# One plain block moved behind the Strassen pairs of a graph layer, with its sums and buffers rearranged

**Trace summary.** The page is one execution under the profiler, slowest core; times in us unless marked ns, Lnnn a source line. Parts: engine busy times, 40 slices in busy tenths (PEclk is TensorE's granted clock), DMA queues, the critical chain, the costliest instruction groups (busy, mean ns, idle before and its releaser), DMA issues. The chain is left out here.

```text
span 513.2 us, 7699 instructions
## 1 busy us (share of the span) xinstructions
PE 499.2 (97%) x2955; PEld 306.6 (60%) x2955; DVE 443.6 (86%) x631; ACT 224.1 (44%) x383; POOL 139.1 (27%) x187
## 2 busy tenths in 40 slices
PE   7999999999999999999999999999999999999991
PEld 7788657465554444444444444444446888888881
DVE  5898788987797889879879888857999999999985
ACT  4688767897483134333333324322234314224222
POOL 2654000535235716400000000000213324624611
PEclk9999999999999999999999999999999999999997
DMA  8910544939589853423233323213011101021023
GB/s 293 402 44 1 189 180 128 342 109 296 214 163 270 327 163 125 148 98 122 90 116 99 107 91 116 85 39 123 22 39 65 43 22 63 21 83 62 23 83 103
DMA packets 36221, 65.51 MB, mean 128 GB/s; under 512 B 11096, under 2 KB 11864, under 8 KB 36056
## 3 DMA queue, kind: packets, MB, share of 16 engines
q1 hardware_dynamic: 33792, 57.55, 34.3%
q0 software_dynamic: 2240, 7.34, 3.8%
q10 hardware_dynamic: 152, 0.13, 0.1%
HBM read 50.33 MB, written 11.53 MB: 121 GB/s over the span
## 5 line engine op out<-in xcount | busy, mean ns | idle before, releaser
L1375 PE MATMUL ps<-nat,bb 128*128 128x512 f16 x768 | 165.9, 379 | 0.0
L1375 PEld LDWEIGHTS ps<-nat,bb 128*128 128x128 f16 x768 | 75.1, 98 | 90.6
L1304 PE MATMUL ps<-q_u,at_hi 128*128 128x512 f16 x256 | 97.0, 379 | 0.0
L1304 PE MATMUL ps<-q_u,at_lo 128*128 128x512 f16 x256 | 97.0, 379 | 0.0
L606 ACT ACTIVATE bb<-sa,dk 128x512 f16<-128x512 f32 x64 | 44.0, 717 | 113.0 <-DVE sa L909 68.8
L473 POOL TENSOR_TENSOR rv<-mv,cst 128x1 f32<-128x1 f32 x15 | 13.5, 899 | 241.3 <-DVE mv L898 177.7
L925 DVE SCALAR_TENSOR_TENSOR bb<-sa,dk,bb 128x512 f16<-128x512 f32 x64 | 46.2, 748 | 20.1 <-ACT bb L606 20.0
L573 ACT ACTIVATE x1t<-lnb,rv 128x512 f32<-128x512 f32 x31 | 24.7, 808 | 60.9 <-POOL rv L480 60.9
L853 DVE SCALAR_TENSOR_TENSOR at_lo<-ps,s_a,at_hi 128x512 f16<-128x512 f32 x56 | 39.4, 745 | 9.8 <-ACT at_hi L550 9.7
L550 ACT ACTIVATE at_hi<-ps,s_a 128x512 f16<-128x512 f32 x56 | 37.9, 685 | 18.5 <-PE ps L1271 9.7
L909 DVE SCALAR_TENSOR_TENSOR sa<-at_lo,inv_a,sa 128x1024 f32<-128x1024 f16 x32 | 44.2, 1382 | 1.1
(11 more groups left out here) (172 smaller groups left out, 873.8 us busy)
## 6 DMA issues: line engine op xcount, KB each, us to landing
sa<-in_adj_dram SPq DMA_DIRECT2D x32, 512.0 KB, 3.6
nat<-in_adj_dram SPq DMA_DIRECT2D x29, 512.0 KB, 7.6
lnb<-in_x_dram SPq DMA_DIRECT2D x16, 256.0 KB, 4.0
x_scratch<-x1t POOLq DMA_DIRECT2D x16, 256.0 KB, 3.8
lnb<-x_scratch SPq DMA_DIRECT2D x16, 256.0 KB, 2.7
out_dram<-x1t SPq DMA_DIRECT2D x15, 256.0 KB, 2.1
at_hi<-in_x_dram SPq DMA_DIRECT2D x3, 1024.0 KB, 13.4
z_scratch<-bb POOLq DMA_DIRECT2D x12, 256.0 KB, 5.0
```

The lines of the kernel that those rows point to most:

```text
L1304: mm = nc.tensor.matmul(ps[:, m % J, :], a[:, k, m * P:(m + 1) * P], q_sb[:, k, :], start=(k == 0 and a is at_hi), stop=(k == NB - 1 and a ...
L1375: mm = nc.tensor.matmul(ps[:, u_bank(i), :], bb[:, n % 2, a, kk, j * P:(j + 1) * P], z[:, k, t, :], start=(k == 0 and a + t == 0), stop=(k ...
```

**Old kernel.**

| what | value |
|---|---|
| measured time, median of 3 | 514.43 us |
| profiled execution: time, span | 515.0 us, 513.2 us |
| PE, DVE, ACT, POOL busy | 499.2, 443.6, 224.1, 139.1 us |
| mean ns of one matmul of 512 columns (L1398), of 256 columns (L1436) | 379, 273 |
| end of the last matmul of the last pair (L1436 at 502.46, 0.27 long) | 502.73 us |
| merged(3): its first instruction (L995), its first aggregate (L1047) | 472.67, 478.45 us |
| merged(4): its first instruction (L995) | 492.27 us |
| matmuls begun in 380 to 390 us, 400 to 410 us | 48, 94 |
| median time from issue to landing of a block of x_scratch | 2.7 us |

**Reference program.**

```python
# layer 0: 4-bit input, 3-bit weight
support = relu(quant(x) @ quant(weight)); q = quant(support)
x1 = layernorm(x + adj @ q * delta)
# layer 1 (names shortened)
S = (adj + adj.T) * 0.5 + eye
d = S.sum(1) ** -0.5
y = Coefficient2 @ (d[:, None] * S * d[None, :]) @ x1   # Coefficient2 is adj here
out = layernorm(x1 + y)
```

**Change tried.** Block 15 is no longer one of the plain blocks at the front of the stage. It becomes the last block of all, computed plainly behind the six pairs in two pieces, 384 and 128 columns wide, into two PSUM banks. The six pairs are the same rows as before, and the last pair loses the special order that it had as the last work. The first half of mix 0 (four sums of parts and two differences) is put ahead of the low parts of the last four blocks of u on VectorE, and mix 2 ahead of blocks 1 and 14. To allow this the buffers for the sums move from bb and nat to nat and sa, and one for the mixed u moves from sa to bb; FORMS names other places for the mixed quarters of adj.

```diff
@@ -38,10 +38,12 @@
     WN = F * F
     EARLY = 2
     FH = F // 2
-    ROWS = (0, 1, 14, 15, 2, 3, 4, 5, 6, 7, 8, 9, 10, 11, 12, 13)
-    PLAIN = 4
+    ROWS = (0, 1, 14, 2, 3, 4, 5, 6, 7, 8, 9, 10, 11, 12, 13, 15)
+    PLAIN = 3
     PAIRS = 6
-    FORMS = (((14, 0), (15, 0), (14, 1), (15, 1)), ((2, 0), (3, 0), (3, 1), (5, 0))) * 3
+    FORMS = (((14, 0), (3, 0), (14, 1), (2, 0)),) + (((3, 1), (14, 0), (5, 0), (14, 1)), ((2, 0), (3, 0), (7, 0), (4, 0))) * 2
+    FORMS = FORMS + FORMS[1:2]
+    LAST = (slice(0, 3 * F // 4), slice(3 * F // 4, F))
 
     x_blk = x.rearrange("(b p) f -> b p f", p=P)
     x_rows = x.rearrange("(b p) f -> p b f", p=P)
@@ -118,8 +120,9 @@
         at_hk = at_hi[:, :, :].rearrange("p (k t) c -> p k t c", t=2)
         at_lk = at_lo[:, :, :].rearrange("p (k t) c -> p k t c", t=2)
         bb_f = bb[:, :, :, :, :].rearrange("p n a k f -> p (n a k f)")
-        mix_f = [bb_f.bitcast(F32)[:, 0:2 * F], bb_f.bitcast(F32)[:, 2 * F:4 * F], nat[:, 1, 0:2 * F], nat[:, 1, 2 * F:4 * F]]
-        t_outer = sa[:, :, :, :].rearrange("p n k f -> p (n k f)").bitcast(F16).rearrange("p (k t f) -> p k t f", k=J, t=2)
+        mix_f = [nat[:, 1, 0:2 * F], nat[:, 1, 2 * F:4 * F], sa[:, 0, :, :].rearrange("p k f -> p (k f)"),
+                 sa[:, 1, :, :].rearrange("p k f -> p (k f)")]
+        t_outer = bb_f.rearrange("p (k t f) -> p k t f", k=J, t=2)
         parts = [t[:, h * J:h * J + J, 1, 2 * P:3 * P].bitcast(F32) for t, h in ((at_hk, 0), (at_hk, 1), (at_lk, 0))]
         part1, part2, part3 = parts
 
@@ -211,6 +214,8 @@
         u_free = sem("u_free")
         x5_ready = sem("x5_ready")
         x5_free = sem("x5_free")
+        half_ready = sem("half_ready")
+        half_sum = sem("half_sum")
         last_rstd = sem("last_rstd")
         last_out = sem("last_out")
         st_end = sem("st_end")
@@ -422,7 +427,7 @@
                 sp.wait_ge(ln_out, NB + m + 1)
                 sp.dma_start(out_blk[ROWS[m]], x1t[:, i, :]).then_inc(st_o[i], 16)
             sp.wait_ge(last_out, 1)
-            sp.dma_start(out_blk[ROWS[NB - 1], :, 0:F // 2], x1t[:, 1, 0:F // 2]).then_inc(st_o[1], 16)
+            sp.dma_start(out_blk[NB - 1, :, 0:F // 2], x1t[:, 1, 0:F // 2]).then_inc(st_o[1], 16)
             for i in range(2):
                 sp.wait_ge(st_o[i], 16 * (NB // 2))
             sp.wait_ge(st_end, 16)
@@ -620,11 +625,13 @@
                     if w == 1:
                         act.wait_ge(x5_ready, 2)
                     if w == 2:
-                        act.wait_ge(x5_ready, 3 if s < 2 else PLAIN)
+                        act.wait_ge(x5_ready, PLAIN)
+                        if s == 3:
+                            act.wait_ge(prod, 1)
                     if w == 3:
-                        act.wait_ge(prod, 3)
+                        act.wait_ge(prod, (3, 3, 4, 5)[s])
                     if w > 3:
-                        act.wait_ge(prod, 7 * (w - 3))
+                        act.wait_ge(prod, 7 * (w - 3) + (1 if w == 4 else 0))
                     nc.scalar.activation(mixed_out(w, order[s], 0), mixed(w)[(1, 0, 2, 3)[s]], ACT.Copy,
                                          scale=0.25).then_inc(mix_hi, 1)
 
@@ -724,20 +731,18 @@
             mix_high(0)
             normalise(NB)
             mix_high(1)
+            mix_high(2)
             normalise(NB + 1)
             normalise(NB + 2)
-            mix_high(2)
-            normalise(NB + 3)
             mix_high(3)
             for r in range(PAIRS):
                 p1_copy(r)
                 if r < PAIRS - 2:
                     mix_high(4 + r)
                 normalise(NB + PLAIN + 2 * r)
-                if r < PAIRS - 1:
-                    normalise(NB + PLAIN + 2 * r + 1)
+                normalise(NB + PLAIN + 2 * r + 1)
             act.wait_ge(last_out, 2)
-            act.dma_start(out_blk[ROWS[NB - 1], :, F // 2:F], x1t[:, 1, F // 2:F]).then_inc(st_end, 16)
+            act.dma_start(out_blk[NB - 1, :, F // 2:F], x1t[:, 1, F // 2:F]).then_inc(st_end, 16)
 
         @block.vector
         def _(dve):
@@ -939,7 +944,7 @@
                 nc.vector.scalar_tensor_tensor(out=deg[:, :], in0=colsum[:, :, S], scalar=inv_a[:, S:S + 1],
                                                in1=deg[:, :], op0=ALU.mult, op1=ALU.add).then_inc(dg_step, 1)
 
-            def mix(w):
+            def mix(w, half=None):
 
                 v = mixed(w)
 
@@ -953,29 +958,39 @@
                     nc.vector.scalar_tensor_tensor(out=mixed_out(w, f, 1), in0=v[n], scalar=0.25, in1=mixed_out(w, f, 0),
                                                    op0=ALU.mult, op1=ALU.subtract).then_inc(mix_lo, 1)
 
-                if w == 0:
-                    dve.wait_ge(u_free, NB)
-                if w == 1:
-                    dve.wait_ge(ld_ust, 16)
-                part(0)
-                part(1)
-                part(2)
-                dve.wait_ge(mix_part, 4 * w + 2)
-                nc.vector.tensor_tensor(v[1], v[0], v[1], ALU.subtract if w < 2 else ALU.add).then_inc(mix_sum, 1)
-                part(3)
-                dve.wait_ge(mix_part, 4 * w + 3)
-                nc.vector.tensor_tensor(v[0], v[2], v[0], ALU.subtract).then_inc(mix_sum, 1)
-                dve.wait_ge(mix_sum, 4 * w + 1)
-                if w < 2:
-                    nc.vector.tensor_tensor(v[2], v[2], v[1], ALU.subtract).then_inc(mix_sum, 1)
-                else:
-                    nc.vector.tensor_tensor(v[2], v[1], v[2], ALU.subtract).then_inc(mix_sum, 1)
-                low(0)
-                dve.wait_ge(mix_part, 4 * w + 4)
-                dve.wait_ge(mix_sum, 4 * w + 3)
-                nc.vector.tensor_tensor(v[3], v[3], v[2], ALU.subtract).then_inc(mix_sum, 1)
-                for s in range(1, 4):
-                    low(s)
+                def begin():
+                    if w == 0:
+                        dve.wait_ge(u_free, H)
+                        dve.wait_ge(b_used, 3 * (NB - 1) + 8)
+                    if w == 1:
+                        dve.wait_ge(u_free, NB)
+                        dve.wait_ge(ld_ust, 16)
+                    if w > 0:
+                        dve.wait_ge(mix_lo, 4 * w)
+                    part(0)
+                    part(1)
+                    part(2)
+                    dve.wait_ge(mix_part, 4 * w + 2)
+                    nc.vector.tensor_tensor(v[1], v[0], v[1], ALU.subtract if w < 2 else ALU.add).then_inc(mix_sum, 1)
+                    part(3)
+                    dve.wait_ge(mix_part, 4 * w + 3)
+                    nc.vector.tensor_tensor(v[0], v[2], v[0], ALU.subtract).then_inc(mix_sum, 1)
+
+                def rest():
+                    dve.wait_ge(mix_sum, 4 * w + 1)
+                    first, second = (v[2], v[1]) if w < 2 else (v[1], v[2])
+                    nc.vector.tensor_tensor(v[2], first, second, ALU.subtract).then_inc(mix_sum, 1)
+                    low(0)
+                    dve.wait_ge(mix_part, 4 * w + 4)
+                    dve.wait_ge(mix_sum, 4 * w + 3)
+                    nc.vector.tensor_tensor(v[3], v[3], v[2], ALU.subtract).then_inc(mix_sum, 1)
+                    for s in range(1, 4):
+                        low(s)
+
+                if half != 1:
+                    begin()
+                if half != 0:
+                    rest()
 
             def merged(r):
 
@@ -994,7 +1009,7 @@
                 dve.wait_ge(p1_copied, r + 1)
                 nc.vector.scalar_tensor_tensor(out=ts[:, i, left], in0=ps[:, bank, left], scalar=one, in1=xe[:, i, left],
                                                op0=ALU.mult, op1=ALU.add).then_inc(merge, 1)
-                dve.wait_ge(prod, 7 * r + (5 if r == PAIRS - 1 else 6))
+                dve.wait_ge(prod, 7 * r + 6)
                 nc.vector.scalar_tensor_tensor(out=part2, in0=quarters(ps[:, bank + 1, left]), scalar=sixteen, in1=part1,
                                                op0=ALU.mult, op1=ALU.add).then_inc(merge, 1)
                 dve.wait_ge(merge, n + 1)
@@ -1011,37 +1026,19 @@
                                             ALU.add).then_inc(merge, 1)
                 dve.wait_ge(ln_out, NB + p)
                 dve.wait_ge(merge, n + 7)
-                last = r == PAIRS - 1
-
-                def second_left():
-                    nc.vector.scalar_tensor_tensor(out=ts[:, 1 - i, left], in0=ps[:, bank + 3, left], scalar=four,
-                                                   in1=xe[:, 1 - i, left], op0=ALU.mult, op1=ALU.add).then_inc(merge, 1)
-
-                if not last:
-                    second_left()
-                dve.wait_ge(prod, 7 * r + (6 if last else 7))
+                nc.vector.scalar_tensor_tensor(out=ts[:, 1 - i, left], in0=ps[:, bank + 3, left], scalar=four,
+                                               in1=xe[:, 1 - i, left], op0=ALU.mult, op1=ALU.add).then_inc(merge, 1)
+                dve.wait_ge(prod, 7 * r + 7)
```

(45 more changed lines are left out.)

**Forecast.** VectorE was to set the end: merged(5) starts at 501.0, block 15's aggregate comes at 510.85, and 4.6 us more gives span 515.4, 2.2 us longer. Predicted time 516.5 us, range 514.3 to 518.2.

**After the run.** Run time went up by 0.54%.

The kernel became slower: a median of 518.35 us over 6 runs (517.46 to 519.44) against 515.02 us over 6 of the kernel before. The ratio is 1.0054, 95% interval 1.004 to 1.0069, which is 2.8 us; the two medians lie 3.3 us apart. The profiled execution took 517.5 us with a span of 515.7 us; before it was 515.0 us and 513.2 us.

What follows compares the result with a forecast made beforehand.

Steps and rivals of the forecast that it cites:

- VectorE had a lead, the change takes it, and VectorE sets the end.: In the pairs: they start 10 us sooner, VectorE cannot, so TensorE waits for low parts and VectorE sets the end.
- The early sums' gain is lost.: Ahead of block 0: early sums fill idle 7.1 us, mix 0 ends some 7 us earlier, then waits for block 0.
- All up to merged(5) comes 1.6 us earlier.: VectorE's stream ahead of the last pair: without block 15's sum and moments, merged(5) starts at 501.0 instead of 502.6.
- TensorE will wait, but adds nothing at the end.: TensorE at the end: waits for mixes' low parts, starts block 15 near 496.7, ends by 507 to 509.5, adding nothing.
- The last pair in its ordinary order takes 5.8 us to its first aggregate, then 2.3 us until the slot is free, then 1.75 us.: VectorE's tail: first aggregate at 506.8, block 15 started at 509.1, its aggregate at 510.85 instead of 508.62.
- The strongest way to a faster kernel: Last hand-over: x loaded and slot free when TensorE ends at 507, giving about 512.5 us; faster by over 0.3%: 0.12.

Runs made afterwards that it cites:

- both edits: Changed kernel with separate tiles for block 15 and the first half of mix 1 ahead of block 0's sum: 512.55 us median of 6, ratio 0.994.

**Why the prediction was right, and where its terms were off.**

The prediction said 516.5 us, 2.1 us more than the 514.43 us known then. Measured were 518.35 us against 515.02 us of the kernel before, by the ratio 2.8 us more. The median lies 0.15 us above the forecast range of 514.3 to 518.2 us; the ratio applied to 514.43 us gives 517.2, inside it. The direction is right.

The main cause: VectorE's stream of work sets the end, before the change and after it, and the change puts block 15's sum and statistics at the very end of that stream, behind a wait for a buffer slot, and takes the special order from the last pair. The times from the start of merged(5), VectorE's work on the last pair, to the end of the profiled span show it:

| kernel | merged(5) begins | from there to the end |
|---|---|---|
| before | 502.59 | 10.6 us |
| early sums and exchanged buffers alone, block 15 in front | 503.00 | 10.6 us |
| changed | 501.64 | 14.1 us |
| changed, separate tiles for the last block | 501.95 | 12.4 us |
| changed, first half of mix 1 early | 497.21 | 14.0 us |
| changed, separate tiles and first half of mix 1 early | 499.29 | 12.4 us |

The tail costs 3.4 us more with block 15 in it, and the wait for the slot is 1.6 to 1.7 us of that. With the early sums and the exchanged buffers alone in the old kernel the ratio was 1.0001 (0.999 to 1.0011), so the whole loss came with the move of block 15 and the orders that follow from it. No run put the special order of the last pair back by itself; its 0.7 us is read from the traces. That VectorE's stream sets the end of the changed kernel is shown by the run that filled VectorE's idle time before block 0 with the first half of mix 1 (four sums and two differences of parts of u): with TensorE's work and the tail unchanged it took 513.29 us, 4.3 us less by the ratios (0.997 against 1.0054).

- **"VectorE had a lead, the change takes it, and VectorE sets the end."** Half right. The lead was lost, and TensorE, without a gap before, waited 5.1 us in the pairs. But VectorE's stream had set the end before too: its last pair waited for no product, and the last one, ready at 502.73 us, was taken up at 507.67. So the lost lead explains TensorE's waits and not the loss of time.
- **"The early sums' gain is lost."** Right. VectorE's idle time before u's low parts fell from 7.12 to 0.30 us and came back as 7.19 us before block 0's sum. With the early sums put back the ratio was 1.0058 (1.0042 to 1.0074), as with them.
- **"All up to merged(5) comes 1.6 us earlier."** This step failed in its size. Merged(5) began 0.95 us earlier, and only 0.48 us earlier when counted from the last low parts ahead of the stage (341.54 us before, 341.07 after). Block 15's 1.6 us did leave, but VectorE's waits for x blocks were 1.6 us and not 0.67. I had taken them as unchanged. With the x loads of a pair issued together they were gone, and the ratio fell from 1.0054 to 1.0014, which is 2.1 us. That the change itself made them longer is not shown: they were 1.27 us in the old kernel with the early sums, block 15 still in front.
- **"TensorE will wait, but adds nothing at the end."** TensorE began block 15 at 497.52 us (forecast 496.7) and ended at 508.16 us, within the forecast 507 to 509.5. With separate tiles for the last block VectorE ran through it without a pause and scaled it 1.65 us sooner, though TensorE ended no sooner. The times of that run (ratio 1.0045, 1.0023 to 1.0067) don't settle the gain; with mix 1's half early as well the same tiles took the ratio from 0.997 (0.9954 to 0.9985) to 0.994 (0.992 to 0.9961), and these intervals overlap slightly.
- **"The last pair in its ordinary order takes 5.8 us to its first aggregate, then 2.3 us until the slot is free, then 1.75 us."** Measured were 5.67, 2.37 (507.31 to 509.68) and 1.82 us. From the last aggregate to the end it was 4.2 us and not 4.6: the last two stores, of 128 KB each, landed 1.7 and 1.8 us after their issue, where before it was 2.0 and 2.1. The Trainium skill, "DMA: Bandwidth & Descriptors", section "Anatomy of one DMA — SWDGE (gpsimd) path", gives about 2.0 us of fixed cost for a DMA issued by GpSimd, most of it the receipt of the write. These two stores are issued by SyncE and ScalarE; their 1.7 to 2.1 us lie near that figure, and no run here splits them.
- **The strongest way to a faster kernel,** a slot free when TensorE ends, didn't happen: the slot was free 1.4 us after the last matmul.

That the forecast of 2.2 us more span came so near the measured 2.5 is in part luck. Counted from the same last low parts the loss was 174.63 - 171.66 = 2.97 us: the gain ahead of merged(5) was 1.1 us smaller than forecast, and the shorter end gave 0.4 us back. The profiled execution of the changed kernel also stood 0.5 us earlier at these low parts.

Moving block 15 to the end isn't shown to be bad or good as such. With the first half of mix 1 in VectorE's idle 7.2 us the kernel with block 15 last beat the one before (513.29 us), and with separate tiles as well it took 512.55 us. But the old kernel with the early sums has the same idle 7.19 us, and mix 1's half was not tried there. My estimate from the traces: the edit took 3.1 us off VectorE's stream behind mix 2, and the old kernel's last product lay ready 4.9 us before VectorE took it, so 515.2 - 3.1 = 512.1 us, no worse than the best kernel here.

**What to carry to other kernels.**

Before moving work behind a loop, compare the two streams of the loop by period: here VectorE needed 19.5 us for a pair and TensorE 17.9, so VectorE's stream was the one to price. Ask what the moved work adds to the end of the slower stream, and which buffer it must wait for there; the waits that the faster stream gains cost nothing by themselves. Work pulled into an idle gap pays only if the next wait in that engine's order isn't for something whose time is fixed; look at what ends the next gap, and put further work ahead of it. A load behind a store in one queue inherits everything that the store waits for.

**What the runs showed of the hardware.**

- TensorE's matmuls of 128 columns with a new 128x128 weight each followed one another every 0.056 us (three steps from 505.32 to 505.49), those of 384 columns every 0.16 us (three steps from 497.52 to 498.00). Cutting the last block in 384 and 128 columns therefore cost little: its 96 matmuls took 508.16 - 497.52 = 10.6 us, where a plain block takes 10 us (48 matmuls of 512 columns began in the 10 us from 380 of the kernel before). The granted clock was 1.00 of 2.4 GHz in these stretches.
- GpSimd's power operation on a column took 1.42 us while VectorE worked on a mix, and 0.55 us in the tail:

```profile
483.69 1.42 POOL L483 TENSOR_TENSOR rv<-rv,nhalf 128x1 f32<-128x1 f32 x1
...
507.83 0.55 POOL L483 TENSOR_TENSOR rv<-rv,nhalf 128x1 f32<-128x1 f32 x1
```

  With separate tiles it also took 0.55 us (from 508.13) beside VectorE's sum of PSUM and SBUF. The Trainium skill, "SBUF — State Buffer", section "SBUF: two separate sides", says that a VectorE instruction with two SBUF inputs and one of GpSimd that reads SBUF exclude each other on a shared pair of ports. The trace agrees for GpSimd: its slow operations stand beside sums of two SBUF operands, the fast ones don't. VectorE's sums showed no delay; beside the slow operation they still began every 1.14 us (483.48, 484.62, 485.75).
- The wait for the second x block of a pair differed from execution to execution: 1.05 us in merged(1) of the changed kernel, none in merged(1) with mix 1's half early, 2.34 us in merged(4) with both edits, against 0.48 us in merged(4) with mix 1's half alone. That it makes up part of the runs' spread is likely but not shown, as each kernel has one profiled execution.
